# Cross-attention and experts in one kernel: a row's normalisation, the tokens' ScalarE work and the token transposes change places within a step

### What does this kernel compute?

```python
def xattn(queries, keys, values, mask, ...):       # 16 batches, 512 tokens, 1601 context rows, width 256
    Q = queries @ Wq + bq; K = keys @ Wk + bk; V = values @ Wv + bv
    scores = jnp.einsum('bik,bjk->bij', Q, K) / SCALE
    scores = jnp.where(mask == 0, -jnp.inf, scores)
    probs = jax.nn.softmax(scores, axis=-1)
    context = jnp.einsum('bij,bjk->bik', probs, V)
    return layernorm(context) * ln_gamma + ln_beta

def ffn(x, wg, w1, b1, w2, b2):                    # 8 experts, each token to its best one
    gates = jax.nn.softmax(xt @ wg, axis=-1)
    expert_idx = jnp.argmax(gates, axis=-1)
    ...
    h = jax.nn.relu(jnp.einsum('ecm,emh->ech', disp, w1) + b1[:, None, :])
    eo = jnp.einsum('ech,ehm->ecm', h, w2) + b2[:, None, :]
    return eo.reshape(E * C, M)[slot] * gate_val[:, None]

x = x + xattn(layernorm(x), ctx_1024, ctx_1024, mask, ...)
x = x + ffn(layernorm(x), ...)
```

### Which lines change?

VectorE normalises the row (`xn2`) directly behind the maximum, and the moments of the tokens come behind the value. ScalarE normalises token tiles 0 and 1 at r = 0, ahead of the evacuation of xn2, and tiles 2 and 3 at r = 1 behind the first probability chunks; the key-bias sums are parted likewise over r = 3 and the next r = 0. ScalarE's cast of the transposed context at r = 1 goes ahead of the evacuation of xn2. At r = 2 VectorE makes the low part of the first weights' product ahead of the context's. TensorE starts the token transposes behind the first two context products.

```diff
@@ -557,6 +557,22 @@
                 if k1 == SK:
                     made.then_inc(S["mask_ready"], 1)
 
+            def tokens_norm(at, of, tiles):
+
+                act.wait_ge(S["shift_set"], at.count(lambda t: t // QT + 2))
+                for i in tiles:
+                    xi = xb[of % 2][:, i, :]
+                    last = a.activation(xi, xi, ACT.Identity, bias=shiftx[:, i:i + 1], scale=rstdx[:, i:i + 1])
+                if i == QT - 1:
+                    last.then_inc(S["xnorm_done"], 1)
+
+            def kb_sums(of, tiles):
+
+                act.wait_ge(S["kb_prod_set"], of + 1)
+                for i in tiles:
+                    xi = xb[of % 2][:, i, :]
+                    a.activation(xi, xi, ACT.Copy, accum_out=kb_sum[:, i:i + 1]).then_inc(S["kb_sum_set"], 1)
+
             def probs_high(at, c):
                 t = at.t
                 g = ("probs", t - 1, c)
@@ -577,6 +593,10 @@
                         probs_high(at, c)
                     if tile_ok(t) and c in (1, 2):
                         mask_prep(at, c - 1)
+                    if batch_ok(b + 1) and r == 1 and c in (0, 1):
+                        tokens_norm(at, b + 1, (2 + c,))
+                    if batch_ok(b) and r == 0 and c in (0, 1):
+                        kb_sums(b, (2 + c,))
                 if batch_ok(b + 1) and r == 1:
                     for k in range(KT):
                         g = ("xn", b + 1, k)
@@ -595,26 +615,19 @@
                     act.wait_ge(S["below_set"], at.count(lambda t: t // QT))
                     a.activation(gates[:].rearrange("p i e -> p (i e)"), below[:].rearrange("p i e -> p (i e)"),
                                  ACT.Exp).then_inc(S["gates_done"], 1)
+                if batch_ok(b + 1) and r == 0:
+                    tokens_norm(at, b + 1, (0, 1))
+                if batch_ok(b + 1) and r == 1:
+                    ctxT_high(at, (b + 1) % 2, 0)
                 if batch_ok(b + 1) and r == 2:
                     qk_high(at, 0)
                     ctx_high((b + 1) % 2, 0, at.count(lambda t: t // QT + 2))
                     qk_high(at, 1)
+                if batch_ok(b + 1) and r == 3:
+                    kb_sums(b + 1, (0, 1))
                 if tile_ok(t - 3):
                     g = ("xn2", t - 3, 0)
                     evac(at, g, t, 1, xn2T[:].rearrange("p k q -> p (k q)"), turn[TURN_NO[g] % 2][:, 0:KT * P])
-                if batch_ok(b + 1) and r == 0:
-                    act.wait_ge(S["shift_set"], at.count(lambda t: t // QT + 2))
-                    for i in range(QT):
-                        xi = xb[(b + 1) % 2][:, i, :]
-                        last = a.activation(xi, xi, ACT.Identity, bias=shiftx[:, i:i + 1], scale=rstdx[:, i:i + 1])
-                    last.then_inc(S["xnorm_done"], 1)
-                if batch_ok(b + 1) and r == 1:
-                    ctxT_high(at, (b + 1) % 2, 0)
-                if batch_ok(b + 1) and r == 3:
-                    act.wait_ge(S["kb_prod_set"], at.count(lambda t: t // QT + 2))
-                    for i in range(QT):
-                        xi = xb[(b + 1) % 2][:, i, :]
-                        a.activation(xi, xi, ACT.Copy, accum_out=kb_sum[:, i:i + 1]).then_inc(S["kb_sum_set"], 1)
                 if tile_ok(t - 1):
                     act.wait_ge(S["sum_inv"], at.count(lambda t: t))
                     act.wait_ge(S["out_full"], at.count(lambda t: t))
@@ -785,15 +798,6 @@
                     dve.wait_ge(S["max_raw"], at.count(lambda t: t + 1))
                     STT(out=negmax[:, o:o + 1], in0=rowmax[:, o:o + 1], scalar=kb, in1=kb,
                         op0=ALU.add, op1=ALU.subtract, reverse1=True).then_inc(S["max_neg"], 1)
-                if stats:
-                    token_moments(at)
-                if tile_ok(t - 2):
-                    dve.wait_ge(S["small_full"], at.count(nth(SMALL_NO, ("value", t - 2), t)))
-                    TT(out=value[:], in0=small[:, D:2 * D], in1=bv_all[:], op=ALU.add).then_inc(S["small_read"], 1)
-                if batch_ok(b + 1) and r == 1:
-                    for k in range(KT):
-                        g = ("xn", b + 1, k)
-                        low(at, g, t, QT, xnT_lo[:, k, :], turn[TURN_NO[g] % 2][:], xnT_hi[:, k, :])
                 if tile_ok(t - 3):
                     k, i = (t - 3) // QT % 2, (t - 3) % QT
                     if tile_ok(t - 4):
@@ -801,6 +805,15 @@
                     dve.wait_ge(S["rstd2"], at.count(lambda t: t - 2))
                     TS(xn2[:], row[k][:, i, 0:D], mv2[:, 0:1], row[k][:, i, D + 1:D + 2], ALU.subtract, ALU.mult) \
                         .then_inc(S["xn2_done"], 1)
+                if tile_ok(t - 2):
+                    dve.wait_ge(S["small_full"], at.count(nth(SMALL_NO, ("value", t - 2), t)))
+                    TT(out=value[:], in0=small[:, D:2 * D], in1=bv_all[:], op=ALU.add).then_inc(S["small_read"], 1)
+                if stats:
+                    token_moments(at)
+                if batch_ok(b + 1) and r == 1:
+                    for k in range(KT):
+                        g = ("xn", b + 1, k)
+                        low(at, g, t, QT, xnT_lo[:, k, :], turn[TURN_NO[g] % 2][:], xnT_hi[:, k, :])
                 if tile_ok(t - 2):
                     dve.wait_ge(S["small_read"], at.count(nth(SMALL_READ, ("value", t - 2), t)))
                     v.bn_stats(bn1[:], value[:]).then_inc(S["bn1_set"], 1)
@@ -818,8 +831,8 @@
                 if batch_ok(b + 1) and r == 1:
                     ctxT_low(at, (b + 1) % 2, 0)
                 if batch_ok(b + 1) and r == 2:
+                    qk_low(at, 0)
                     ctxT_low(at, (b + 1) % 2, 1)
-                    qk_low(at, 0)
                     qk_low(at, 1)
                 if batch_ok(b - 1) and r == 3:
                     places(at)
@@ -1025,11 +1038,10 @@
                         attn_turn(at)
                     if tile_ok(t - 1):
                         probs_turn(at, c)
-                if batch_ok(b + 1) and r == 1:
-                    xn_turn(at, 0)
                 if tile_ok(t - 1):
                     attend(at, 0, 2)
                 if batch_ok(b + 1) and r == 1:
+                    xn_turn(at, 0)
                     xn_turn(at, 1)
                 if tile_ok(t - 1):
                     attend(at, 2, 4)
```

### Where does the old version spend its time?

One profiled execution on the slowest core, in us unless ns is written; L12 is line 12 of the kernel. 1 busy time (PEld: TensorE's weight loads), 2 busy tenths in 40 slices (PEclk: granted clock), 3 DMA queues, 4 the chain that ended last, 5 costly groups with the idle time before them and its releaser, 6 DMA issues. The chain is left out here.

```text
span 1342.6 us, 23704 instructions
## 1 busy us (share of the span) xinstructions
PE 1249.1 (93%) x8625; PEld 1158.0 (86%) x8625; DVE 987.4 (74%) x2360; ACT 756.0 (56%) x1415; POOL 562.6 (42%) x548
## 2 busy tenths in 40 slices
PE   4899999999999999999999999994699999999996
PEld 3899898898998989989989899993599899998996
DVE  3667887877878778787777877774477777687774
ACT  4776667766667676676766667661143343333331
POOL 2343445443454434544344443544043364254342
PEclk7999999999999999999999999996799999999998
DMA  5866625445354453443634535330322331231200
GB/s 189 273 217 215 216 91 202 147 150 195 103 191 156 137 196 129 164 175 118 211 131 147 184 101 204 106 110 19 131 76 73 112 99 61 89 120 59 84 29 13
DMA packets 96964, 181.93 MB, mean 136 GB/s; under 512 B 8880, under 2 KB 76822, under 8 KB 96720
## 3 DMA queue, kind: packets, MB, share of 16 engines
q1 hardware_dynamic: 90704, 166.31, 37.1%
q0 software_dynamic: 6144, 14.09, 2.8%
HBM read 149.38 MB, written 33.82 MB: 136 GB/s over the span
## 5 line engine op out<-in xcount | busy, mean ns | idle before, releaser
L916 PE MATMUL outp<-ctx_hi,probsT_hi 128*128 128x256 f32 (+1 forms) x832 | 245.2, 295 | 0.0
L918 PE MATMUL outp<-ctx_hi,probsT_lo 128*128 128x256 f32 (+1 forms) x832 | 233.6, 281 | 0.0
L917 PE MATMUL outp<-ctx_lo,probsT_hi 128*128 128x256 f32 (+1 forms) x832 | 233.1, 280 | 0.0
L1237 ACT ACTIVATE hid_hi<-hid 128x512 fp32r<-128x512 f32 x128 | 80.9, 632 | 242.0 <-DVE hid L1285 242.0
L916 PE MATMUL scores<-ctxT_hi,qkT_hi 128*128 128x402 f32 x512 | 198.7, 388 | 3.6 <-DVE rowmax L776 2.0
L668 DVE TENSOR_TENSOR probsT_lo<-turn,probsT_hi 128x512 fp32r<-128x512 f32 (+1 forms) x256 | 149.9, 586 | 55.4 <-ACT probsT_hi L517 53.7
L918 PE MATMUL scores<-ctxT_hi,qkT_lo 128*128 128x402 f32 x512 | 177.3, 346 | 0.0
L917 PE MATMUL scores<-ctxT_lo,qkT_hi 128*128 128x402 f32 x512 | 177.3, 346 | 0.0
L517 ACT ACTIVATE probsT_hi<-turn 128x512 fp32r<-128x512 f32 (+1 forms) x256 | 131.5, 514 | 78.3 <-PE turn L970 69.5
L916 PEld LDWEIGHTS outp<-ctx_hi,probsT_hi 128*128 128x128 f32 (+1 forms) x832 | 157.1, 189 | 2.8
L1285 DVE TENSOR_SCALAR hid<-hps,b_t 128x512 f32<-128x512 f32 x128 | 95.7, 748 | 85.7 <-PE hps L1326 85.4
(11 more groups left out here) (160 smaller groups left out, 3258.5 us busy)
## 6 DMA issues: line engine op xcount, KB each, us to landing
mask_in<-in_mask_BxSxS_ik SPq DMA_DIRECT2D x64, 800.5 KB, 4.5
ctxT_lo_raw<-in_ctx_1024T SPq DMA_DIRECT2D x32, 804.0 KB, 7.3
room<-in_L_ffn_w SPq DMA_DIRECT2D x16, 1024.0 KB, 5.6
ctx_lo_raw<-in_ctx SPq DMA_DIRECT2D x16, 640.0 KB, 7.1
slots<-blank SPq DMA_DIRECT2D x8, 1040.0 KB, 10.1
rows<-slots SPq DMA_DIRECT2D x16, 520.0 KB, 3.4
room<-in_x SPq DMA_DIRECT2D x16, 512.0 KB, 9.2
ctx_lo_raw<-in_ctx SPq DMA_DIRECT2D x16, 512.0 KB
```

The lines of the kernel that those rows point to most:

```text
L916: mm(out, w_hi, m_hi, start=first, stop=False)
L917: mm(out, w_hi, m_lo, start=False, stop=False)
L918: return mm(out, w_lo, m_hi, start=False, stop=last)
```

### What were the times without the change?

| | |
|---|---|
| median of 3 runs | 1343.47 us (1342.74 to 1346.29) |
| the profiled execution, its span | 1344.38 us, 1342.6 us |
| TensorE (PE) busy | 1249.1 us, 93% of the span |
| VectorE (DVE) busy | 987.4 us, 74% |
| ScalarE (ACT) busy | 756.0 us, 56% |
| GpSimd (POOL) busy | 562.6 us, 42% |
| mean granted clock of TensorE | 0.975 |

### What happened to the run time?

Slower: a run takes 3.6% more time than it did.

The changed kernel takes 1391.92 us (1391.34 to 1396.41, 4 runs) against 1344.88 us before (1342.74 to 1346.85, 4 runs). The ratio is 1.0358, 95% interval 1.0333 to 1.0382: 47 us slower. The profiled execution took 1396.41 us.

The account below looks back on a forecast made before the run. TensorE bounds the attention stage; per batch, a new 2.6 us wait against 1.3 us removed, then 0.32 us removed with 0.1 to 0.3 back, net 1.0 to 1.2 us over 14 batches, 14 to 16 us more: 1358 us, range 1346 to 1368.

Parts of the forecast that it names:

- the direction: Whole kernel: the change makes it slower, by 14 to 16 us; chance of slower 0.77.
- The new wait of 2.6 us in the first step: TensorE ahead of its logit products: two token normalisations, held by the shift, delay the transposed row's evacuation; 2.6 us.
- The part of the later shift: Row and value now stand ahead of the moments, so the shift the normalisations need comes 0.65 us later.
- The three old waits: TensorE's waits for row, attention output and transpose bank, 0.71, 0.58 and 0.32 us per batch, expected to be removed.
- 0.1 to 0.3 us return in the second step: Second step of a batch: later probability evacuations and the context cast ahead of xn2T bring back 0.1 to 0.3 us.
- Net 1.0 to 1.2 us per batch: Attention stage: new wait less removed waits plus returned ones, 1.0 to 1.2 us more in each of 14 batches.
- The rival named ahead: Shift early enough, xn2T ready for TensorE, three waits gone without return: about 1321 us; faster by over 0.3% had 0.13.

### Why was the prediction wrong?

The prediction had the direction and the new wait behind it, and missed the size, because it left out what the granted clock costs behind such a wait. It said 1358 us, 1346 to 1368, and the kernel took 1391.92 us, 47 us more than before where 14 to 16 were forecast.

The main cause of the loss is that the change puts two token normalisations ahead of the transposed row's evacuation on ScalarE, in the first step of a batch. They wait for the shift (the per-token term of the normalisation, made by VectorE and GpSimd), and TensorE stands still for 2.51 us ahead of its logit products; the granted clock then falls to 0.50 for 3.4 or 6.9 us. With these two normalisations alone put back behind the evacuation, the kernel took 1348.18 us (ratio 1.0024 to the kernel before) and the clock stayed at 1.00 from 100 to 850 us: about 44 of the 47 us.

- **The new wait of 2.6 us in the first step: right.** The trace after shows 2.51 us, with the shift as the thing waited for (1.22 us of idle ScalarE), then 1.09 us for two normalisations. ScalarE keeps its order: the evacuation's input was there from 387.1 on, while ScalarE idled ahead of the normalisations. The Trainium skill, "Perfetto Trace Analysis", section "Tensor Engine Instruction (MATMUL, LD_WEIGHTS)", says of VectorE, ScalarE and GpSimd that they are strictly first-in, first-out; the trace agrees.
- **The part of the later shift: right.** It was sized at 0.65 us, and the shift starts 2.50 us behind the negated maximum (386.03 to 388.53) where it was 1.85 us before (423.05 to 424.90). With only VectorE's moments of the tokens put back in front, the wait fell from 2.5 to 1.5 us, about half of it because TensorE came later, and the kernel took 1377.25 us.
- **The three old waits (for the row, the output copy and a token transpose's bank) go: right in the changed kernel, but not a gain that can be had by itself.** Of 21.3 us between 100 and 850 us, 0.4 are left. Once the long wait was taken away by putting the two normalisations behind the evacuation, 8.1 us for the output copy returned, with 8.0 us for the evacuated row and 5.3 us for a low part of the probabilities: 23.3 us of waits where the kernel before has 26.6, and 1348.18 us where it has 1343.85. With the context's cast and the key-bias sums also put behind the evacuation, 2.4 us of the 8.0 were left, 7.5 us of another wait had appeared, and the time was 1347.91 us.
- **0.1 to 0.3 us return in the second step: too small, and in another step.** The wait of the first step was 2.51 us in every batch. Twelve of these lie between 100 and 850 us and leave 5.3 us of the 35.4 for the other 13 waits on the evacuated row, 0.41 us each. They come in the fourth step, where two key-bias sums now stand ahead of the evacuation, and not in the second.
- **Net 1.0 to 1.2 us per batch: the step that failed.** It took a wait of TensorE to cost its own length. The waits did grow by 1.1 us per batch, from 2.0 us (0.71 + 0.58 + 0.32 and 0.40 in two shorter ones) to 3.1 us (2.51 + 0.41 + 0.17). But the batch grew by 3.2 us: from 55.42 to 58.61 us, the mean of 12. The missing term is the granted clock. It was 1.00 from 100 to 850 us before, with waits of up to 0.9 us at a time, and mean 0.97 after. The sum with it, per batch: 1.1 us of waits and, at the prices measured below, 1.55 us for a short fall (10 of these 12 batches) or 3.1 us for a long one (2 of them), 1.8 us in the mean, make 2.9 of the 3.2 us; the last 0.3 us per batch are not accounted for. 3.2 x 14 batches are 45 of the 47 us, and the first shift of the execution alone comes 2.1 us later than before.

That the clock has a price apart from the wait was shown in the kernel before with only the normalisations split and moved (1365.85 us). There the wait was 1.1 us in every batch, and the clock fell in only 6 of 13: the batches took 56.2 us where it held, 57.8 us behind a short fall and 59.3 us behind a long one. The changed kernel with the moments in front gives the same prices: 56.2 us where the clock held and 57.8 us with a short fall. The Trainium skill, "TensorE: Matmul & The Clock Gate", section Terms, puts the penalty at the throttled time multiplied by the share of pulses withheld. At half clock that is an estimate of 1.7 us for a fall of 3.4 us, and the trace agrees: 1.55 us.

The rival named ahead, that the shift is early enough and about 1321 us result, did not occur: in all three kernels with the normalisations ahead of the evacuation, ScalarE stood idle for the shift first, 1.22, 0.69 and 0.58 us.

### What carries over to other kernels?

In a list that an engine works off in order, work that waits for something late must not stand ahead of work that is ready and that the bounding engine needs, even if it is work of 1 us: here two normalisations turned into 2.5 us of waiting. On a TensorE that is always busy, look at the granted clock behind each new wait and count the two costs apart; removing many waits of 0.5 us may bring nothing, because the next one stands right behind them, while a new one of 1 to 2.5 us cost 1.55 or 3.1 us on top of its length here, when the clock fell. Before counting waits as gains, ask which engine is next to be late: with two of the three waits really gone (the row's and the bank's), others of nearly their size stood in their place. Two of them were VectorE's: each time one of its instructions took 2.6 to 2.9 us and ended with a long pass of GpSimd that had begun just ahead of it, and TensorE waited for what VectorE had to do next.

### What did the runs show of the hardware that was not expected?

- The granted clock fell to 0.50 behind waits of 1.1 to 2.5 us in a stage in which TensorE is otherwise busy almost all the time (709.83 of 750 us), and it stayed there for 3.4 or 6.9 us of full work. Waits of up to 0.9 us in the kernel before, and of up to 1.0 us where the two normalisations stood behind the evacuation, left it at 1.00.
- It does not fall every time: behind a wait of 2.5 us in 13 of 13 batches, of 1.5 us in 12 of 14, of 1.1 us in 6 of 13. In that last kernel the wait was 1.06 us in a batch where the clock held, at 209 us, and 1.06 us in one where it fell, at 150 us, both times with another of about 0.7 us some 2 us ahead. What picks the batches was not tried.
- The fall comes at the end of the idle stretch or behind it, not at its start. With TensorE idle from 388.1 us and at work again from 390.64, windows of 0.5 us show 1.00 up to 390.5 and 0.51 from there on. A batch later TensorE works again from 450.50, and the fall comes 1.4 us behind that: the window from 448 to 452 still shows 0.99 and the next 0.58.
- VectorE's instruction times changed with the place of GpSimd's passes. The same write of the row (128x256) took 0.47 us beside no pass, 1.63 us when it started 1.1 us into a pass of 2.42 us, and 2.62 us when it started 0.1 us into it; it ended about 0.3 us behind the pass both times. An instruction on 128x4 took 2.91 us beside a pass of 2.96 us.
